# Expert layers: six input buffers with a new gather order, and the down layer in strips of 32 slots

### What does this kernel compute?

```python
def moe_apply(x, combine, dispatch, W, b):
    disp = jnp.einsum('sec,sd->ecd', dispatch, x)
    h = jnp.einsum('ecd,edf->ecf', disp, W) + b[:, None, :]
    return jnp.einsum('sec,ecf->sf', combine, h)

def per_group(xf, lw, lb):
    combine, dispatch = top2_dispatch(xf, Wg, C)      # C = 86 slots for each of E = 24 experts
    h = moe_apply(xf, combine, dispatch, W1, b1)      # 128 -> 512
    h = layer_norm(h, lw, lb)
    h = jax.nn.relu(h)
    return moe_apply(h, combine, dispatch, W2, b2)    # 512 -> 128
out = jax.vmap(per_group)(xg, ln_hid_w, ln_hid_b)     # 4 groups
return layer_norm(out + x, ln_out_w, ln_out_b)
```

### Which lines change?

The down layer no longer multiplies 96 slots of one expert at a time (stationary 128 x 96). It takes each tile of 128 rows as it lies, and multiplies its four strips of 32 slots, each by the W2 of its expert, into the four strips of the output's 128 partitions: twelve matmuls with a stationary of 128 x 32 for each chunk, where there were four. The bias is added by four matmuls instead of one. ScalarE's relu writes its 384 columns in order instead of by experts, VectorE's weighting is 128 x 384 instead of 96 x 512, and the results lie in DRAM by tiles. The separate gate table of 96 rows goes.

There are six input buffers instead of four, two of them used in the expert stage alone, and the inputs of units 10 and 11 (the last of the second group) are gathered ahead of the partner rows of the first group.

```diff
-NXS = 4
+NXS = 6
+FIRST_X = 4
 STAGES = ("x0 x1 x2 x3 x4 x5 x6 x7 x8 x9 "
-          "h0 h1 h2 h3 x10 h4 x11 h5 x12 x13 x14 x15 "
+          "x10 x11 h0 h1 h2 h3 h4 h5 x12 x13 x14 x15 "
...
-            for n in range(NXS):
+            for n in range(FIRST_X):
...
-        YS = [kept.take(EB, D)[0:ROWS], sb("e_ys1", [ROWS, EB, D])]
+        YS = [kept.take(TPB, D), sb("e_ys1", [P, TPB, D])]
+        XS = R["XS"] = R["XS"] + [kept.take(TPB, D), sb("e_xs", [P, TPB, D])]
...
-                    pool.wait_ge(xt_mm, n - NXS + 1)
+                    if n >= NXS:
+                        pool.wait_ge(xt_mm, n - NXS + 1)
...
-            inputs(4, 10)
-            partners(0, 4)
-            inputs(10, 11)
-            partners(4, 5)
-            inputs(11, 12)
-            partners(5, 6)
+            inputs(FIRST_X, 12)
+            partners(0, 6)
...
-                    mm(out[0:ROWS, :], I3[:, eb:eb + 1].broadcast_to([P, ROWS]), BS[:, FF:FF + EB * D],
-                       start=True, stop=False, skip_group_check=True)
+                    for e in range(EB):
+                        mm(out[32 * e:32 * e + 32, 0:TPB * D].rearrange("p (j d) -> p j d", j=TPB),
+                           I3[:, eb:eb + 1].broadcast_to([P, 32]),
+                           BS[:, FF + e * D:FF + (e + 1) * D].unsqueeze(1).broadcast_to([P, TPB, D]),
+                           start=True, stop=False, skip_group_check=True)
                 pe.wait_ge(ht_done, FC * m + c + 1)
-                for e in range(EB):
-                    last = mm(out[0:ROWS, e * D:(e + 1) * D], HT[c][:, e * ROWS:(e + 1) * ROWS], W2[:, eb * EB + e, c, :],
-                              start=False, stop=c == FC - 1, skip_group_check=True)
+                for j in range(TPB):
+                    for e in range(EB):
+                        last = mm(out[32 * e:32 * e + 32, j * D:(j + 1) * D], HT[c][:, j * P + 32 * e:j * P + 32 * e + 32],
+                                  W2[:, eb * EB + e, c, :], start=False, stop=c == FC - 1, skip_group_check=True)
...
-                    src = pN[k % 2][:, 0:TPB * P].rearrange("p (j g s) -> p j g s", j=TPB, g=EB)
-                    nc.scalar.activation(HT[c][:].rearrange("p (g j s) -> p j g s", g=EB, j=TPB), src,
-                                         ACT.Relu, bias=lnh[:, 1, h, c:c + 1], scale=lnh[:, 0, h, c:c + 1]
+                    nc.scalar.activation(HT[c][:], pN[k % 2][:, 0:TPB * P], ACT.Relu, bias=lnh[:, 1, h, c:c + 1], scale=lnh[:, 0, h, c:c + 1]
                                          ).then_inc(ht_done, 1)
...
-                nc.vector.tensor_tensor(YS[m % 2][:], pY[m % 2][0:ROWS, :].rearrange("p (e d) -> p e d", e=EB),
-                                        G96[0:ROWS, h, eb * EB:(eb + 1) * EB].unsqueeze(2).broadcast_to([ROWS, EB, D]),
+                nc.vector.tensor_tensor(YS[m % 2][:], pY[m % 2][:, 0:TPB * D].rearrange("p (j d) -> p j d", j=TPB),
+                                        G128[:, h, eb * TPB:(eb + 1) * TPB].unsqueeze(2).broadcast_to([P, TPB, D]),
                                         ALU.mult).then_inc(ys_done, 1)
```

More of the change, by code:

```diff
@@ L1429, in values @@
         c.wait()
-        c.run(nc.vector.scalar_tensor_tensor(W.g, self.eidx, float(ROWS), W.sl, ALU.mult, ALU.add))
-        c.mark(nc.vector.tensor_copy(self.take, W.g))
+        c.mark(nc.vector.tensor_copy(self.take, W.row))
     def spread(self, h):
@@ L1451, in map_rows @@
         nc.vector.tensor_copy(MAP.rearrange("p q e r -> p (q e r)"), bank[0:ROWS, 0:3 * NE]).then_inc(R["map_read"], 1)
-        self.v.wait_ge(R["map_read"], h + 1)
-        nc.vector.tensor_copy(R["G96"][0:ROWS, h, :], MAP[:, 2, :, :].rearrange("p e r -> p (e r)"))
     def last_rows(self, h, bank):
@@ L1957, in expert_layers @@
         X, ident, W1, W2 = R["X"], R["ident"], R["W1"], R["W2"]
-        IDX, G128, G96, take, BS, I3, lnh = R["IDX"], R["G128"], R["G96"], R["take"], R["BS"], R["I3"], R["lnh"]
-        XS = R["XS"]
+        IDX, G128, take, BS, I3, lnh = R["IDX"], R["G128"], R["take"], R["BS"], R["I3"], R["lnh"]
         kept = Room(R["qk"][:])
@@ L2022, in y_store @@
                 sp.wait_ge(ys_done, m + 1)
-                sp.dma_start(DR["y"][h][eb * EB:(eb + 1) * EB, :, :].rearrange("e r d -> r e d"), YS[m % 2][:]
+                sp.dma_start(DR["y"][h][eb * TPB:(eb + 1) * TPB, :, :].rearrange("t p d -> p t d"), YS[m % 2][:]
                              ).then_inc(ys_out[m % 2], 16)
@@ L2113, in results @@
                     for k in range(2):
-                        gather(nc, R, place("y", h, 2 * i + k), YA[:, i, k, :], DR["y"][h].rearrange("e r d -> (e r) d"),
+                        gather(nc, R, place("y", h, 2 * i + k), YA[:, i, k, :], DR["y"][h].rearrange("t p d -> (t p) d"),
                                take[:, h * GT + i, k:k + 1])
-            inputs(4, 10)
-            partners(0, 4)
-            inputs(10, 11)
-            partners(4, 5)
-            inputs(11, 12)
-            partners(5, 6)
+            inputs(FIRST_X, 12)
+            partners(0, 6)
             inputs(12, 16)
@@ L2579, in build @@
         R["onesb"], R["before"] = (R["ones"][:, i * P // 2:(i + 1) * P // 2].bitcast(BF16) for i in range(2))
-        R["IDX"], R["G128"], R["G96"] = sb("rows_of", [P, GR, 2, NT], I32), sb("gate_of", [P, GR, NT]), sb("gate_96", [P, GR, NE])
+        R["IDX"], R["G128"] = sb("rows_of", [P, GR, 2, NT], I32), sb("gate_of", [P, GR, NT])
         R["take"], R["lnh"] = sb("take", [P, T, 2], I32), sb("ln_hid", [P, 2, GR, FC])
-        R["XS"] = [sb(f"x_in{i}", [P, TPB, D]) for i in range(NXS)]
+        R["XS"] = [sb(f"x_in{i}", [P, TPB, D]) for i in range(FIRST_X)]
         R["BS"], R["I3"] = sb("bias_split", [P, FF + EB * D], BF16), sb("expert_hot", [P, NE], BF16)
@@ L2591, in build @@
               "h": [nc.dram_tensor(f"h_rows{h}", (NT, P, FF), F32, kind="Internal").ap() for h in range(GR)],
-              "y": [nc.dram_tensor(f"y_rows{h}", (NE, ROWS, D), F32, kind="Internal").ap() for h in range(GR)]}
+              "y": [nc.dram_tensor(f"y_rows{h}", (NT, P, D), F32, kind="Internal").ap() for h in range(GR)]}
         second_scores(nc, R, A, S)
```

### What did one profiled run look like?

How to read it: one execution, slowest core, us unless ns; L and a number is a source line. 1 busy time by engine, 2 the same in 40 slices (tenths; PEclk the granted TensorE clock), 3 DMA queues, 4 the chain that set the end, 5 groups by cost and what they waited for, 6 DMA issues and landing times. The chain is left out here.

```text
span 1106.6 us, 19255 instructions
## 1 busy us (share of the span) xinstructions
PE 903.3 (82%) x6570; PEld 418.8 (38%) x6570; DVE 560.5 (51%) x1961; ACT 781.9 (71%) x1146; POOL 354.4 (32%) x335
## 2 busy tenths in 40 slices
PE   3958988859999999999899999989787668687830
PEld 2755764402122222222122233223565437346830
DVE  7489779931054443434451543326423216558666
ACT  1237765779999999999899999945654534664610
POOL 5413455733000000000000003135865672665733
PEclk9668999969999999999899999989799789998975
DMA  5000001544432121212021112547877453666742
GB/s 171 1 1 1 1 1 43 136 125 157 140 97 82 34 56 44 63 44 61 25 64 45 39 50 64 165 128 222 163 160 215 141 119 117 198 176 182 148 124 57
DMA packets 91324, 106.74 MB, mean 96 GB/s; under 512 B 12957, under 2 KB 63902, under 8 KB 91114
## 3 DMA queue, kind: packets, MB, share of 16 engines
q1 hardware_dynamic: 77512, 77.03, 23.3%
q0 software_dynamic: 12224, 27.80, 11.9%
q10 hardware_dynamic: 1506, 0.89, 0.3%
HBM read 69.10 MB, written 36.57 MB: 95 GB/s over the span
## 5 line engine op out<-in xcount | busy, mean ns | idle before, releaser
L1687 ACT ACTIVATE s_e<-s_ps 128x1024 f32<-128x1024 f32 x512 | 476.9, 1067 | 14.6 <-PE s_ps L1857 13.5
L1870 PE MATMUL s_acc<-s_e,s_v 128*32 128x512 f32 x2048 | 276.1, 611 | 0.7 <-ACT s_e L1687 0.7
L1304 POOL DMA_INDIRECT x_in<-x_tokens,rows_of x72 | 70.8, 983 | 451.7 <-DVE rows_of L1460 415.5
L1857 PE MATMUL s_ps<-qk 51*128 51x512 bf16 x1024 | 181.0, 389 | 22.9 <-ACT s_e L1687 9.9
L1857 PEld LDWEIGHTS s_ps<-qk 51*128 51x128 bf16 x1024 | 41.3, 93 | 274.1 <-ACT s_e L1687 255.3
L2207 PE MATMUL e_py<-w,qk 128*96 128x128 f32 x768 | 107.2, 288 | 2.6 <-issue 2.3
L2178 PE MATMUL e_ph<-w,qk 128*32 128x512 f32 x576 | 84.5, 662 | 28.0 <-ACT e_hs L2270 14.9
L2207 PEld LDWEIGHTS e_py<-w,qk 128*96 128x96 f32 x768 | 98.6, 176 | 5.9 <-issue 3.9
L2302 ACT ACTIVATE qk<-e_pn,ln_hid 128x384 f32<-128x384 f32 x96 | 63.0, 666 | 52.6 <-PE e_pn L2192 26.7
L2270 ACT ACTIVATE e_hs<-e_ph,gate_of 128x512 f32<-128x512 f32 x54 | 36.8, 688 | 55.9 <-PE e_ph L2181 28.6
L1304 POOL DMA_INDIRECT e_ya<-y_rows,take x64 | 62.8, 982 | 39.6 <-issue 32.5
(11 more groups left out here) (456 smaller groups left out, 1403.7 us busy)
## 6 DMA issues: line engine op xcount, KB each, us to landing
h_rows<-e_hs SPq DMA_DIRECT2D x54, 256.0 KB
w<-in_w SPq DMA_DIRECT2D x10, 768.0 KB, 5.9
qk<-parts_k SPq DMA_DIRECT2D x64, 96.0 KB
qk<-parts_k SPq DMA_DIRECT2D x64, 64.0 KB
h_rows<-x_res SPq DMA_DIRECT2D x16, 256.0 KB
parts_q<-b_parts SPq DMA_DIRECT2D x16, 192.0 KB, 2.8
parts_k<-b_parts SPq DMA_DIRECT2D x16, 192.0 KB, 2.8
qk<-parts_q SPq DMA_DIRECT2D x64, 48.0 KB
```

What stands on the lines that cost most here:

```text
L1304: nc.gpsimd.indirect_dma_start(dst, None, rows, bass.IndirectOffsetOnAxis(ap=idx, axis=0), compute_op=op).then_inc(R["landed"][k % FLIGHT] ...
L1687: nc.scalar.activation(E[g % 4][:, 2 * pair:2 * pair + 2, :], pS[BUFFER["score", 2 * g + pair]][:].rearrange("p (a s) -> p a s", a=2), ACT ...
L1857: last = nc.tensor.matmul(pS[BUFFER["score", 2 * g + pair]][:, a * CH:(a + 1) * CH], K[c % 2][rows, pair, j * P:(j + 1) * P], Q[c % 2][row ...
L1870: last = nc.tensor.matmul(acc[hu % 2][32 * h:32 * h + 32, :], V4[c % 2][:, j, h, :], E[g % 4][:, h, :], start=j == 0, stop=j == TB - 1)
```

### How long did it take before?

| | us |
|---|---|
| median of 3 timed runs (1104.52 to 1119.4) | 1112.49 |
| the profiled execution | 1108.32 |
| its span | 1106.6 |
| PE busy in the span | 903.3 (82%) |
| ScalarE busy | 781.9 (71%) |
| VectorE busy | 560.5 (51%) |
| GpSimd busy | 354.4 (32%) |

### Did it help?

The kernel now needs 3.5% more time.

The changed kernel took 1153.8 us (median of 10 runs, 1146.69 to 1163.02) against 1117.78 us for the kernel before (10 runs, 1104.52 to 1122.23). The ratio (not the quotient of these two medians) is 1.0349, 95% interval 1.0302 to 1.0396: slower, by about 36 us. Its profiled execution has a span of 1147.3 us, 40.7 more than before. In four of the kernels of the experiments one execution was more than 1.5% above the fastest of its kernel (1676.16, 1128.14, 1137.41 and 4589.89 us), and such slow executions are left out of the times and ratios given there.

What follows compares the result with a forecast made beforehand. After 731 us no single engine was the bound: TensorE paced the down products, GpSimd waited between groups. Down products 11 us, early inputs about 3 and buffers 1 or 2 made about 15 us less: 1098 us, range 1082 to 1116.

Steps and rivals of the forecast that it cites:

- 11 us from shorter down products: Down layer after 731 us: three units on the path in each of three groups, five in the last, 14 x 0.8 us.
- 24 records with 18 columns took 0.41 us, so issue and weight loads are no limit: TensorE's down products: a profile row of 24 such records was taken to show the new chunk's 24 records can issue fast enough.
- four strips run side by side: Down products: 8 records of 512 columns took 1.04 us, so strips overlap; the new chunk was put at 0.65 to 0.7 us.
- 0.17 to 0.2 us less a chunk: Down products on TensorE: saving per chunk against the old 0.87 us, 0.8 us a unit.
- The relu should fall from 666 ns to near 473: ScalarE's relu in the down layer: to near a plain copy of the same shape, so ScalarE can follow.
- The early inputs and the buffers: Early inputs remove a wait of about 3 us (unit 10, 792 us); buffers free GpSimd at 949 us, 1 or 2 us.
- The way to the other side: Down chunks: short strips don't overlap, 1.4 us a chunk, 30 to 50 us, 1145 us; chance 0.10 slower by over 2%.

### Why was the prediction wrong?

The main cause: the down layer in strips issues 2304 matmul records, each with its weight load, where there were 768. A chunk (one of the four blocks of 128 features of a unit) has 24 of them instead of 8 in about the same time, and such a dense stretch of TensorE's instructions stalls when GpSimd issues a train of plain gathers, those that copy rows without adding. The time between starts of down matmuls of one chunk that lie more than 0.45 us apart grew from 3.3 to 63.6 us, and TensorE stood idle 41.0 us just before down matmuls, 39.2 of it waiting for nothing the profile shows, against 2.6 and 2.3 before; the kernel went from 1117.78 to 1153.8 us. A version with the same strips, the same columns and a third of the matmuls (it leaves out the slots of two tiles of three and puts other products in their place) took 1114.83 us, with 1.5 us idle.

- The forecast was 1098 us, range 1082 to 1116, from a sum of 11 us from shorter down products, 3 from the early inputs and 1 or 2 from the buffers. It missed in sign and size.
- "24 records with 18 columns took 0.41 us, so issue and weight loads are no limit": this step failed. The row of 24 records was taken at 807.62 us, where GpSimd issued nothing (its gathers stand still from 806.34 to 808.48 us). The rate it shows is right for such a place, but the forecast put what GpSimd's gathers do to it at nothing, without a row. Beside plain gathers, chunks of 24 records that take 0.6 us took up to 12.9. With 68 of the gathers left out (the inputs of the third and fourth group, the results of the second and third) and every TensorE instruction kept, the idle time fell from 41.0 to 13.5 us. The kernel before had the hint: in its timeline of TensorE, inside such a train (GpSimd's gathers from 896 to 913.5 us):

```profile
900.88 0.40 PE L2181 MATMUL e_ph<-bias_split,expert_hot 128*32 128x512 bf16 x4
905.23 1.93 PE L2178 MATMUL e_ph<-w,qk 128*32 128x512 f32 x8 [3.95 <-issue]
...
910.90 0.32 PE L2207 MATMUL e_py<-w,qk 128*96 128x128 f32 x1 [0.46 <-issue]
912.26 0.27 PE L2192 MATMUL e_pn<-ident,e_hs 128*128 128x128 f32 x1 [1.04 <-issue]
```

  These are up matmuls of 512 columns, old down products and a transpose, so less dense matmuls are not safe from it either; there it happened seldom.
- That four strips run side by side held: undisturbed, 24 records of 128 columns reach the next use of TensorE in 0.79 us from start to start, less than the old 0.87 (also from start to start), though more than the 0.65 to 0.7 forecast. "0.17 to 0.2 us less a chunk", the 11 us of the sum, failed all the same, because it took the transposes between the chunks as unchanged. They went from 0.33 to 0.48 us, and a chunk from 1.20 to 1.27. The version with a third of the matmuls has 1.26 and came out level with the kernel before (ratio 0.9984, 0.9941 to 1.0028), so the 11 us were not there even without stalls. The Trainium skill, "TensorEngine Tiling (Array Packing)", section "Key Properties", says that changing the tiling mode, not just the tile, drains TensorE; the trace is in line with it, with 0.48 us for three 128-column transposes behind strips and 0.33 behind 96-column products.
- "The relu should fall from 666 ns to near 473" failed: it stayed at 667. The copy that stood as its measure also has the shape 128 x 384, but neither a bias nor a scale; the order of the output was not what the relu's time depended on. Whether bias and scale make up the difference was not tried.
- The early inputs and the buffers: the kernel before with the new order and five buffers took 1106.03 us against 1116.98 (ratio 0.9896, 0.9799 to 0.9993), which fits the few microseconds forecast but doesn't show them. With the strips no gain is seen: with the down layer in strips, four buffers and the old order the kernel took 1.027 times the kernel before (1.0151 to 1.0389), with six and the new order 1.0349 times (1.0302 to 1.0396). A likely reason is in the trace of the changed kernel. Six buffers let GpSimd issue twelve gathers in a row, from 732.7 to 747.4 us, and in that train ScalarE, whose matmul had started at 742.29, came to its tile at 746.13. It started here:

```profile
746.13 0.69 ACT L2269 ACTIVATE e_hs<-e_ph,gate_of 128x512 f32<-128x512 f32 x1 [5.68 <-remote]
```

  The first down unit begins at 798.1 us there, at 789.5 before, and at 791.1 with strips and four buffers. Two more versions with strips and six buffers begin it at 796.5 and 797.3, and one more with four buffers and the old products at 790.3, so it goes with the buffers and the order of gathers and not with the strips.
- The way to the other side that the forecast named, 24 records at 60 ns each because short strips don't overlap, 1145 us, came near in time by coincidence. No row stood behind the 60 ns, and the mechanism was another: the strips do overlap, and the records are not slower evenly but run on or stand still.

Why TensorE stalls beside the gathers is open. One candidate is the fetching of its instructions: the page of the profile counts 56 packets of instructions on queue 8 against 43 before, in the trace 16384 bytes each. The Trainium skill, "Runtime: NRT & Kernel Launch", section "Instruction fetch mechanics", says that the sequencer fetches 16 KB blocks of 256 instructions by a DMA queue of its own while it runs, mostly hidden. The counts agree: 13 more blocks of 256 are 3328 instructions, near the 3216 more matmul and load records. But the view of the DMA queues from 912 to 930 us, most of which is the longest stall, lists only these two queues and no packet of instructions (the packets of queue 8 around it start at 910.4 and 934.4 us), so a block on its way isn't what TensorE waits for there:

```profile
q0 software_dynamic: 344, 0.69, 18.4%
q1 hardware_dynamic: 552, 0.47, 8.0%
```

Nor is it DMA traffic in general: from 934 to 948 us the engines were 42% busy with DMA at 144 GB/s, GpSimd issued almost nothing, and TensorE was busy 14.00 of 14 us; from 909 to 926 us DMA was 40% busy at 107 GB/s, and TensorE was busy 7.19 of 17. Whether it is the traffic of the gathers, or their issue by GpSimd, was not tried. The last gather of the train is issued by 923.19 us, and TensorE stood still twice more, until 924.22 and until 925.62 us, so the stalls outlast the issue.

### What carries over to other kernels?

Splitting matmuls into strips that run side by side saves columns but multiplies instructions; count both, and look in the profile for "issue" before TensorE's instructions where GpSimd issues gathers. A rate of issue read in a quiet stretch doesn't hold beside such a train: here chunks of 0.6 us took up to 12.9. Strips that alternate with full 128-column products can cost more than they save (here 0.08 us saved in the products and 0.15 lost in the transposes of each chunk), so price the whole period, not the products alone. And idle time before one kind of instruction is not yet lost time: here the stalls grew by 60 us and the kernel by 36, as TensorE had other waits that shrank.

### What did the runs show of the hardware that was not expected?

- TensorE's dense 32-column instructions stood still, for up to 1.66 us at a time, beside plain indirect gathers of GpSimd (0.94 us each, every 1.25 us), in 20 of 38 chunks. Beside accumulating gathers (1.55 us each, every 1.86 us) they did so in none of 13 chunks, and with no gather beside them in 1 of 45.
- Three float32 transposes of 128 columns took 0.48 us from start to start behind products with 32-column weights, and 0.33 behind products with 96-column weights, at a granted clock of 1.00 both times.
- A pair of 96-column float32 matmuls followed by four 32-column bfloat16 ones of 2 columns took 0.51 us a round, the pair alone 0.22, and the kernel 1226.97 us instead of 1116.98.
- A relu of 128 x 384 with bias and scale takes 666 to 667 ns whether its output is permuted or in order.
